# The ninth chunk of a tensor product in fp32 on both 64-row halves of TensorE, behind the second weight layer, in place of its split in two rounded parts

**Profile.** The page is one execution under the profiler, slowest core; times in us unless marked ns, Lnnn a source line. Parts: engine busy times, 40 slices in busy tenths (PEclk is TensorE's granted clock), DMA queues, the critical chain, the costliest instruction groups (busy, mean ns, idle before and its releaser), DMA issues.

```text
span 2792.5 us, 46675 instructions
## 1 busy us (share of the span) xinstructions
PE 2376.8 (85%) x12225; PEld 1711.0 (61%) x12225; DVE 2494.8 (89%) x3345; ACT 1483.3 (53%) x2840; POOL 1921.2 (69%) x1744
## 2 busy tenths in 40 slices
PE   3111589999999999999999999999999999999833
PEld 2000256667677767777677767777677777777511
DVE  7676468999999999999999999999999999999835
ACT  2101255556566656666666656666566666666411
POOL 2552277777777777777777777777777777777230
PEclk8555689999999999999999999999999999999955
DMA  8975222444445444444444444445444445544431
GB/s 242 261 205 139 69 73 82 121 144 147 144 147 147 147 142 150 146 146 146 148 144 144 150 145 146 147 148 148 139 146 146 148 148 148 148 146 144 123 120 47
DMA packets 228907, 399.40 MB, mean 143 GB/s; under 512 B 62578, under 2 KB 93222, under 8 KB 228105
## 3 DMA queue, kind: packets, MB, share of 16 engines
q1 hardware_dynamic: 165910, 277.42, 31.7%
q0 software_dynamic: 53904, 110.47, 16.2%
q10 hardware_dynamic: 8794, 8.14, 0.9%
HBM read 312.90 MB, written 82.94 MB: 142 GB/s over the span
## 4 chain that ended last, share of the span: by engine, by line
PE 46%; DVE 17%; issue 9%; DMA 2%; POOL 2%; DVEq 1%; ACT 0%; SPq 0%; POOLq 0%
PE bank L1180 9%; PE bank L1182 8%; PE bank L1181 8%; DVE xa_t L1677 4%; PE bank L1208 4%; PE bank L1197 4%; DVE x_r L1752 2%; DVE z_l L1685 2%; PE bank L1187 2%; PE bank L1186 2%; PE bank L1262 2%; DVE val L1710 2%; PE bank L1230 2%; PE bank L1175 2%; PE bank L1157 1%
## 5 line engine op out<-in xcount | busy, mean ns | idle before, releaser
L790 POOL DMA_INDIRECT gathered<-xtab_d,src_g x784 | 867.2, 1106 | 295.5 <-issue 207.2
L790 POOL DMA_INDIRECT gathered<-qtab_d,dst_g x784 | 862.3, 1100 | 253.8 <-issue 242.1
L1180 PE MATMUL bank<-z_h,wt_h 128*128 128x512 f32 x1568 | 728.5, 465 | 14.0 <-DVE val L1710 13.9
L932 ACT ACTIVATE z_h<-xa_t 128x512 fp32r<-128x512 f32 x980 | 605.0, 632 | 183.3 <-DVE xa_t L1677 168.7
L1677 DVE TENSOR_TENSOR xa_t<-bank,r_r 128x512 f32<-128x512 f32 x980 | 653.5, 684 | 14.0 <-PE bank L1208 8.0
L1182 PE MATMUL bank<-z_h,wt_l 128*128 128x512 f32 x1568 | 620.8, 396 | 1.0 <-issue 1.0
L1181 PE MATMUL bank<-z_l,wt_h 128*128 128x512 f32 x1568 | 615.5, 393 | 0.0
L1685 DVE TENSOR_TENSOR z_l<-xa_t,z_h 128x1024 fp32r<-128x1024 f32 x392 | 474.3, 1210 | 32.9 <-ACT z_h L932 32.7
L1180 PEld LDWEIGHTS bank<-z_h,wt_h 128*128 128x128 f32 x1568 | 300.6, 192 | 116.3 <-issue 41.9
L1208 PE MATMUL bank<-s,sel 128*128 128x512 bf16 x980 | 349.3, 389 | 9.9 <-issue 7.4
L1182 PEld LDWEIGHTS bank<-z_h,wt_l 128*128 128x128 f32 x1568 | 294.8, 188 | 70.6 <-issue 1.9
(11 more groups left out here) (249 smaller groups left out, 4082.8 us busy)
## 6 DMA issues: line engine op xcount, KB each, us to landing
nrow_d<-x_r SPq DMA_DIRECT2D x196, 288.0 KB
ea<-in_ea_t SPq DMA_DIRECT2D x392, 128.0 KB, 2.9
exb<-exd_d SPq DMA_DIRECT2D x196, 256.0 KB
dmb<-exd_d SPq DMA_DIRECT2D x196, 256.0 KB
ea_c<-in_ea_t SPq DMA_DIRECT2D x56, 448.0 KB
gathered<-xtab_d,src_g POOLq DMA_INDIRECT x784
gathered<-qtab_d,dst_g POOLq DMA_INDIRECT x784
keep_c<-keep_d SPq DMA_DIRECT2D x56, 112.0 KB
```

The costliest lines, as they stand in the source:

```text
L790: rows_in = pool.indirect_dma_start(rows[:, c % 4, k, :], None, table, bass.IndirectOffsetOnAxis(ap=picked[:, s, at:at + 1], axis=0))
L932: act.activation(z_h[:, c % 2, i, :], z[:, i, :], ACT.Copy).then_inc(zh_ok, 1)
L1180: pe.matmul(ps[:, :], wt_h[rows, w, :], high, start=start, stop=False)
```

**Old kernel.**

| what | value |
|---|---|
| time, median of 3 runs | 2789.64 us (2786.83 to 2800.45) |
| span of the profiled execution | 2792.5 us |
| PE busy, share of the span | 2376.8 us, 85% |
| DVE busy | 2494.8 us, 89% |
| ACT busy | 1483.3 us, 53% |
| POOL busy | 1921.2 us, 69% |
| 1000 to 1500 us: PE / DVE / ACT busy | 489.75 / 486.03 / 308.88 us |
| granted TensorE clock there | 1.00 |
| a chunk without batch work (row turn L1262, from 1515.48 to 1526.65 us) | 11.17 us |
| chunks in 1000 us of the loop (1000 to 2000 us) | 86 |

**Task.**

```python
wk = relu(edge_features @ k_w1 + k_b1) @ k_w2 + k_b2      # [E,128], 64 -> 64 -> 128
wv = relu(edge_features @ v_w1 + v_b1) @ v_w2 + v_b2
# x_e: [E,64] gathered node features, sh: [E,9], C: [64,9,128]
acc = sh[:, 0:1] * (x_e @ C[:, 0, :])
for s in range(1, 9):
    acc = acc + sh[:, s:s + 1] * (x_e @ C[:, s, :])
k = acc_with_Cqk * wk ; v = acc_with_Cv * wv
attn = einsum('ehd,ehd->eh', q[edge_src], k)              # then a segment softmax over edge_src
upd = segment_sum(v * alpha)
```

**Patch.** The fifth index leaves the split. Its `z` (64 rows, held twice, once in each half) is no longer rounded by ScalarE nor subtracted by VectorE. The weights of `s` = 8 are kept in fp32, those of `k` in rows 0 to 63 and those of `v` in rows 64 to 127, and two fp32 matmuls of 64 rows and 512 columns read `z` directly, behind `weights` of the next chunk, in the middle of the accumulation. The row turn moves from behind index 3 to behind index 2, and the last of the split matmuls of index 3 signals `acc_ps`. The multiplication that writes `z` of index 4 waits for the chunk before to have been read (`ninth_ps`).

```diff
 # TensorE
-            def split_matmul_last(ps, w, both):
-                pe.matmul(ps[:, :], wt_h[:, w, :], both, start=False, stop=False)
-                return pe.matmul(ps[:, :], wt_l[:, w, :], both, start=False, stop=True)
+            def ninth(j, c):
+                done(pe, z_ok, j, c, NJ)
+                pe.matmul(ps_k[:, :], w9kv[0:D, :], z[0:D, NF, :], start=False, stop=False)
+                pe.matmul(ps_v[:, :], w9kv[D:P, :], z[D:P, NF, :], start=False, stop=False).then_inc(ninth_ps, 1)
             def products(j, c, i):
...
-                if i < 4:
-                    split_matmul(ps_k, CK + i, z_h[:, c % 2, i, :], z_l[:, c % 2, i, :], i == 0)
-                    split_matmul(ps_v, CV + i, z_h[:, c % 2, i, :], z_l[:, c % 2, i, :], i == 0)
-                else:
-                    split_matmul_last(ps_k, CK + i, z_h[:, c % 2, i, :])
-                    split_matmul_last(ps_v, CV + i, z_h[:, c % 2, i, :]).then_inc(acc_ps, 1)
+                split_matmul(ps_k, CK + i, ..., i == 0, i == NF - 1)
+                mm = split_matmul(ps_v, CV + i, ..., i == 0, i == NF - 1)
+                if i == NF - 1:
+                    mm.then_inc(acc_ps, 1)
 # TensorE body
-                for i in range(NJ):
+                for i in range(NF):                       # NF = NJ - 1 = 4
                     if live(j, c):
                         products(j, c, i)
                     if i + 2 < NJ and live(j, c + 1):
                         spread(j, c + 1, i + 2)
                     if i == 1 and live(j, c + 1):
                         weights(j, c + 1)
+                    if i == 1 and live(j, c):
+                        ninth(j, c)
                     s = batch_at(c, 10)
                     if i == 1 and live_batch(j, s):
                         batch_turn(j, s, c)
-                    if i == 3 and live(j, c - LAG):
+                    if i == 2 and live(j, c - LAG):
                         row_turn(j, c - LAG)
 # VectorE
                 if i == 0:
                     done(dve, xt_ok, j, c)
                     past(dve, acc_ps, j, c, 2)
+                if i == NF:
+                    past(dve, ninth_ps, j, c, 1)
 # VectorE outer_low, and its body
-                    dve.tensor_tensor(z_h[D:P, c % 2, NJ - 1, :], z[D:P, NJ - 1, :],
-                                      z_h[D:P, c % 2, NJ - 1, :].bitcast(F32), ALU.subtract).then_inc(zl_ok, 1)
-                if live(j, c):
-                    outer_low(j, c, 2)
 # ScalarE body
-                if live(j, c + 1):
-                    outer_high(j, c + 1, 4)
```

More of the change, by code:

```diff
@@ L27 @@
 NJ = 5
-CK, CV, W1KV = 0, NJ, 2 * NJ
-NW = 2 * NJ + 1
+NF = NJ - 1
+CK, CV, W1KV = 0, NF, 2 * NF
+NW = 2 * NF + 1
 H = 8
@@ L57 @@
 NPC = 2 * BG
-NLOW = (NJ + 1) // 2
+NLOW = NF // 2
 BP = NPC * H
@@ L109, in gnn_two_layers @@
         w2kv = sb("w2kv", [P, O])
+        w9kv = sb("w9kv", [P, O])
         head_sel = sb("head_sel", [P, 2 * BP - H], F32R)
@@ L261, in gnn_two_layers @@
         row = x_flat[:, 2 * G:2 * G + 8 * RW].rearrange("p (b j w) -> p b j w", b=2, j=4)
-        z_h = sb("z_h", [P, 2, NJ, G], F32R)
-        z_l = sb("z_l", [P, 2, NJ - 1, G], F32R)
+        z_h = sb("z_h", [P, 2, NF, G], F32R)
+        z_l = sb("z_l", [P, 2, NF, G], F32R)
         val = sb("val", [P, VR, G])
@@ L345, in gnn_two_layers @@
         masked = sem("masked")
-        b1e_ps = sem("b1e_ps")
         b1e_ok = sem("b1e_ok")
@@ L388, in gnn_two_layers @@
         blank = sem("blank")
-        cuts_ps = sem("cuts_ps")
+        single_ps = sem("single_ps")
         piece_in = sem("piece_in")
@@ L425, in gnn_two_layers @@
         acc_ps = sem("acc_ps")
+        ninth_ps = sem("ninth_ps")
         kq_ok = sem("kq_ok")
@@ L449, in gnn_two_layers @@
                    (wt[:, CV:CV + 4, :], a["c_v"][0:8 * D, :].rearrange("(j p) o -> p j o", p=P)),
-                   (wt[0:D, CK + 4, :], a["c_k"][8 * D:9 * D, :]), (wt[D:P, CK + 4, :], a["c_k"][8 * D:9 * D, :]),
-                   (wt[0:D, CV + 4, :], a["c_v"][8 * D:9 * D, :]), (wt[D:P, CV + 4, :], a["c_v"][8 * D:9 * D, :]),
+                   (w9kv[0:D, :], a["c_k"][8 * D:9 * D, :]), (w9kv[D:P, :], a["c_v"][8 * D:9 * D, :]),
                    (wt[0:D, W1KV, 0:D], a["k_w1"]), (wt[0:D, W1KV, D:P], a["v_w1"]),
@@ L1086, in _ @@
             pe.wait_ge(loaded, ALL_WEIGHTS)
-            pe.matmul(bank[5][0:D, 448:449], w1u[:, :], u0[:, :], start=True, stop=True).then_inc(b1e_ps, 1)
+            pe.matmul(bank[5][0:D, 448:449], w1u[:, :], u0[:, :], start=True, stop=True).then_inc(single_ps, 1)
             pe.wait_ge(find_step, 4)
@@ L1104, in _ @@
             pe.wait_ge(cuts, 1)
-            pe.matmul(bank[6][:, 0:PIECES], ones[0:1, :], l_line, start=True, stop=True).then_inc(cuts_ps, 1)
+            pe.matmul(bank[6][:, 0:PIECES], ones[0:1, :], l_line, start=True, stop=True).then_inc(single_ps, 1)
             with pe.Fori(0, (NC - 2) // 2) as i:
@@ L1145, in _ @@
             pe.wait_ge(sel_done, 1)
-            pe.wait_ge(wtl_ok, 4)
+            pe.wait_ge(wtl_ok, 2)
             pe.wait_ge(head_ok, 2)
@@ L1176, in q_turn, with split_matmul @@
                 tr.then_inc(qt_ps, 1)
-            def split_matmul(ps, w, high, low, start, stop=False, rows=slice(0, P)):
+            def split_matmul(ps, w, high, low, start, stop, rows=slice(0, P)):
                 pe.matmul(ps[:, :], wt_h[rows, w, :], high, start=start, stop=False)
@@ L1215, in products @@
                     past(pe, val_ok, j, c, 1)
-                if i < 4:
-                    split_matmul(ps_k, CK + i, z_h[:, c % 2, i, :], z_l[:, c % 2, i, :], i == 0)
-                    split_matmul(ps_v, CV + i, z_h[:, c % 2, i, :], z_l[:, c % 2, i, :], i == 0)
-                else:
-                    split_matmul_last(ps_k, CK + i, z_h[:, c % 2, i, :])
-                    split_matmul_last(ps_v, CV + i, z_h[:, c % 2, i, :]).then_inc(acc_ps, 1)
+                split_matmul(ps_k, CK + i, z_h[:, c % 2, i, :], z_l[:, c % 2, i, :], i == 0, i == NF - 1)
+                mm = split_matmul(ps_v, CV + i, z_h[:, c % 2, i, :], z_l[:, c % 2, i, :], i == 0, i == NF - 1)
+                if i == NF - 1:
+                    mm.then_inc(acc_ps, 1)
             def scores(j, c):
@@ L1456, in _ @@
             dve.wait_ge(wtl_ok, 1)
-            for w in (CK + 4, CV + 4, W1KV):
-                dve.memset(wt_l[D:P, w, :].bitcast(F32), 0.0).then_inc(wtl_ok, 1)
-            dve.wait_ge(b1e_ps, 1)
+            dve.memset(wt_l[D:P, W1KV, :].bitcast(F32), 0.0).then_inc(wtl_ok, 1)
+            dve.wait_ge(single_ps, 1)
             dve.tensor_tensor(b1e[:, :], bank[5][0:D, 448:449], b1[:, :], ALU.add).then_inc(b1e_ok, 1)
@@ L1498, in _ @@
             dve.tensor_copy(slot_i[:, :], slot_row[:, :]).then_inc(cuts, 1)
-            dve.wait_ge(cuts_ps, 1)
+            dve.wait_ge(single_ps, 2)
             dve.tensor_copy(line_b, bank[6][:, 0:PIECES]).then_inc(cut_step, 1)
@@ L1680, in outer_low @@
             def outer_low(j, c, i):
[L1682 to L1687, removed]
-                    dve.tensor_tensor(z_h[D:P, c % 2, NJ - 1, :], z[D:P, NJ - 1, :],
-                                      z_h[D:P, c % 2, NJ - 1, :].bitcast(F32), ALU.subtract).then_inc(zl_ok, 1)
+                done(dve, zh_ok, j, c, NF, 2 * i + 2 - NF)
+                pair = slice(2 * i, 2 * i + 2)
+                dve.tensor_tensor(z_l[:, c % 2, pair, :], z[:, pair, :], z_h[:, c % 2, pair, :].bitcast(F32),
+                                  ALU.subtract).then_inc(zl_ok, 1)
             def edge_low(j, c):
```

**After the run.** Run time stayed within half a per cent, down by 0.3%.

The changed kernel takes 2782.26 us (median of 14 runs, 2778.61 to 2790.62), the kernel before 2790.89 us (14 runs, 2785.76 to 2800.45). The ratio is 0.997, with a 95% interval of 0.9959 to 0.9981: faster by 0.3%, or 8.6 us, where 30 us were forecast. The profiled execution has a span of 2783.1 us.

What follows compares the result with a forecast made beforehand. TensorE was taken to bound plain chunks, late VectorE those with batch work. Gains of 16 us and 17 us, in sum 33 us of 2789.6, less a little given back, made 2760 us, between 2738 and 2796.

Steps and rivals of the forecast that it cites:

- Price of the new matmuls: TensorE, each chunk: two fp32 matmuls of 512 columns, side by side, take 0.85 us and replace rounded matmuls of 0.93 us.
- The feared serial run: TensorE: the two 512-column matmuls wholly in a row take 1.7 us, 0.8 us a chunk more than removed; kernel 2925 us.
- In a plain chunk that frees nothing, as TensorE sets the pace: Plain chunk: VectorE's removed 0.69 us operation gains nothing; only TensorE's 0.08 us a chunk counts, 196 x 0.08 = 16 us.
- Where the batch's maxima and decays fall ... it should come about 0.6 us earlier: Chunk with batch work, 12.18 us: VectorE, late to empty the banks, comes 0.6 us earlier; 28 x 0.6 = 17 us.
- The next chunk of a batch is longer by TensorE's own transposes, and stays so: Chunk behind the one with the batch's maxima and decays: its extra length is TensorE's transposes, so no gain there.

**Why the prediction was wrong.**

The forecast was 2760 us; 2782.26 us were measured, within the range of 2738 to 2796 us, but with a gain of 8.6 us where 30 us were forecast. **The main cause: with the fifth index's rounded products replaced by the fp32 pair further up in TensorE's order, the fifth spread stood 0.9 us nearer to the end of a chunk's products (2.1 instead of 3.04 us), and VectorE's chain behind that spread became the wait that ends last.** It costs TensorE 0.19 us in a plain chunk, more than the 0.08 us that the cheaper matmuls give, so the loop itself gained nothing. What was won are, as far as the runs show, waits for GpSimd's gathers in the first 28 row turns (one row turn a chunk), 9.45 us in the profiled executions.

- **Price of the new matmuls: right.** The prediction put two fp32 matmuls of 64 rows and 512 columns, one on each half of TensorE, at 0.85 us for the pair, in place of 0.93 us. The trace shows both started at 1505.79 and again at 1506.22, 0.86 us in all. The feared serial run, at 1.7 us, did not come.
- **"In a plain chunk that frees nothing, as TensorE sets the pace", and so TensorE gains 0.08 us a chunk, 16 us in all: wrong, and this is the step that failed.** A plain chunk went from 11.17 to 11.28 us. The sum took the removed matmuls as TensorE's time alone. They were also the time in which VectorE worked off five operations: the multiplication by the fifth spread, two subtractions, and the two that empty the banks. TensorE's pause ahead of a chunk's first products grew from 0.35 us, counted from the start of the transposes before them, to 0.53 us. VectorE waited 8 us for spreads before and 143 us after, in the same execution in which its busy time fell by 133 us. With one of the five moved ahead of the wait, and nothing of TensorE touched, the changed kernel took 2760.63 us, most plain chunks 11.10 to 11.13 us, and the 0.35 us were back. The forecast's time was thus reached, but by a kernel with another order on VectorE. With the fifth spread issued right behind the fp32 pair a plain chunk took 10.99 us. With the row turn alone moved back the kernel stayed at 2782.16 us, so the row turn's new place is not the cause.
- **"Where the batch's maxima and decays fall ... it should come about 0.6 us earlier", 17 us, and "The next chunk of a batch is longer by TensorE's own transposes, and stays so": wrong in size and place.** The first of the two batch chunks, where the 0.6 us were forecast, went from 12.17 to 12.29 us; its pause ahead of the products is the same (0.84 and 0.85 us). The second, which was to stay, went from 12.17 to 11.87 us: it too had waited for VectorE, 0.84 us from the transposes to the products before and 0.64 us after. Together 0.18 us are won for each batch, 28 x 0.18 = 5 us, against 28 x 5 x 0.11 = 15 us lost in plain chunks. About 1.5 us were won at each turn of the loop (the four row turns there sum to 50.8 us on average before, 49.3 us after), and so the 140 row turns behind the first 28 took 1620.20 us before and 1621.14 us after.
- **What the prediction left out: the gathers.** In the kernel before GpSimd gathered without a pause, 1.44 us each, eight a chunk, 11.5 us where a row turn came each 11.57 us. Early in the loop TensorE waited for them (7.9 us between 440 and 700 us), and the changed kernel did not. With three of the eight gathers left out, and so three quarters of the query rows at zero, the kernel before fell from 2794.40 us (the runs beside it) to 2778.36 us, and its first 28 row turns from 331.56 to 321.47 us; the changed kernel stood at 2782.74 us, and its row turns at 322.04 us. So the lead of the change was this. Where the rest of the 16 us was won, beyond the 10 us of these row turns, is not settled. Gathers also took back most of what the early spread gave: it took 0.29 us off a plain chunk but 7 us off the time, with 38.8 us of waits for gathers.

Why the gathers ran faster in the changed kernel can be read from the kept traces, though no run was made for it. From 440 to 700 us TensorE asked for chunks a little more slowly, but GpSimd hardly waited for it (0.9 us), and one gather took 1.04 us (queries) and 1.00 us (features) instead of 1.14 and 1.11 us. The operation that was removed from VectorE read two operands in SBUF. The Trainium skill, "GPSIMD Engine Reference", section "Specifications", says that GpSimd shares its SBUF interfaces with VectorE and is in contention with instructions that have two SBUF inputs. The trace of the kernel before shows a gather that starts beneath an operation with one operand in a bank, and one that starts beneath the removed operation:

```profile
1505.92 0.69 DVE L1707 TENSOR_TENSOR h_all<-bank,qt 128x512 f32<-128x512 f32 x1
...
1506.23 0.94 POOL L790 DMA_INDIRECT gathered<-qtab_d,dst_g  x1 [0.30 <-issue]
...
1507.24 0.69 DVE L1688 TENSOR_TENSOR z_h<-xa_t,z_h 64x512 fp32r<-64x512 f32 x1
...
1507.48 1.27 POOL L790 DMA_INDIRECT gathered<-xtab_d,src_g  x1 [0.30 <-issue]
```

The second takes 0.33 us more. All gathers between 440 and 2600 us, sorted by whether VectorE was, 0.1 us behind the gather's start, in an operation on two SBUF operands (the timeline names two, neither of them a bank), with the mean time of a gather:

| | such an operation | none |
|---|---|---|
| before | 737 gathers, 1.26 us | 757, 0.95 us |
| after | 588, 1.23 us | 903, 0.95 us |
| after, early spread | 639, 1.32 us | 852, 0.94 us |
| after, moved operation | 571, 1.31 us | 919, 0.95 us |

Here the traces agree with the Trainium skill: a gather took about 0.95 us unless it started beneath such an operation, and the change left fewer that did. That is a sorting of what happened and not an experiment. The early spread has the same operations of VectorE at other moments, and more gathers start beneath them. What an edit does to the gathers' pace thus depends on where VectorE's operations fall, not on their number alone.

Not settled: from the last row turn to the end the profiled execution after was 4 us shorter than before. With the row turn alone moved back, which changes nothing there, this tail was 2 us longer again, so a part of it may be chance.

**What to carry to other kernels.**

A matmul taken out of a balanced pipeline is also slack taken from another engine: for each event that the removed work lay behind (here a spread), add up the other engine's operations from there to where TensorE waits for them, and compare with what is left of TensorE's own work. When a chunk on the critical engines is about to fall, look first for an engine that never waits for a free buffer: it has no time left over, and its pace may change with the schedule. A place in the program order that is right in one schedule can cost 1.4% in another.

**What the runs showed of the hardware.**

- fp32 matmuls of 64 rows and 512 columns on the two halves, each accumulating into its own bank in the middle of an fp32r accumulation, start at the same moment and take 0.43 us a piece, two pieces each.
- An indirect gather of 128 rows is not of fixed cost: the same ones took 1.00 to 1.17 us in the mean of one stretch, depending on the variant. It took about 0.95 us in the mean, but 1.2 to 1.3 us where VectorE was in an operation on two SBUF operands just behind its start. GpSimd's copy of the destination indices (128x28 int32), the same in both kernels, took 0.76 us in the mean of three before and 0.22 us after, between 440 and 700 us, that of the source indices beside it 0.70 us after; why is open. GpSimd's groups by line in that stretch, before, then after:

```profile
L785 POOL COPY dst_g<-dst_t 128x28 int32<-128x28 int32 x3 | 2.3, 761 | 0.0
```

```profile
L786 POOL COPY src_g<-src_t 128x28 int32<-128x28 int32 x3 | 2.1, 700 | 0.0
L786 POOL COPY dst_g<-dst_t 128x28 int32<-128x28 int32 x3 | 0.7, 219 | 0.0
```
